# Experts' first bias as one fp32r product for tiles 1 to 3, and the last tile summed and stored in two halves

## The edit

Tiles 1 to 3 multiply the bias in fp32r: `b1` is loaded twice, into rows 0 to 7 and 32 to 39; ScalarE rounds all of it into `b1_hl`, and GpSimd replaces rows 32 to 63 by the remainder. The mask's index row repeats every 32 columns, so that the transposed mask has its ones in row e and again in row 32 + e, and one product adds both parts. The masks of tiles 1 to 3 go to an fp32r buffer, and tile 0 keeps its fp32 product, now of 32 rows. For the last tile, each half of 128 positions gets its own residual and its own store, and for the second half the experts 0 to 3 are summed and added before the last `select1`, and the experts 4 to 7 with the second bias after it.

```diff
+            for row_of in (0, 32):
+                sp.dma_start(b1[row_of:row_of + E, :], W["L1_ffn_b1"]).then_inc(s_small.sem, 16)
...
-            for b in range(B):
+            for b in range(B - 1):
                 sp.wait_ge(d_xD.sem, b + 1)
                 sp.dma_start(out_v[b], x_of(b)).then_inc(s_out.sem, 16)
-            sp.wait_ge(s_out.sem, 16 * B)
+            for t in range(TQ):
+                sp.wait_ge(d_xD.sem, B + t)
+                sp.dma_start(out_v[B - 1][:, t, :], x_of(B - 1)[:, t, :]).then_inc(s_out.sem, 16)
+            sp.wait_ge(s_out.sem, 16 * (B + 1))
...
-            pool.iota(iota_col[:, :], [[1, P]], base=0, channel_multiplier=0, allow_small_or_imprecise_dtypes=True)
+            pool.iota(iota_col[:, :].rearrange("p (a c) -> p a c", c=32), [[0, 4], [1, 32]], base=0, channel_multiplier=0, allow_small_or_imprecise_dtypes=True)
...
+            pool.wait_ge(a_b1H.sem, 1)
+            pool.tensor_tensor(b1_hl[32:64, :], b1[32:64, :], b1_hl[32:64, :], ALU.subtract).then_inc(g_b1L.sem, 1)
+            pool.wait_ge(g_b1L.sem, 1)
...
-                copy(maskT[:, i % 2, :], bank(HEAD_BANK[i])[:, 0:NQ]).then_inc(a_mT.sem, 1)
+                copy(maskT[:, :] if i == 0 else maskT_r[:, i % 2, :], bank(HEAD_BANK[i])[:, 0:NQ]).then_inc(a_mT.sem, 1)
...
             bias_out(0)
             w1_high(0)
+            act.wait_ge(g_fold.sem, G1)
+            copy(b1_hl[:, :], b1[:, :]).then_inc(a_b1H.sem, 1)
...
+            def residual_tile(t):
+                dve.wait_ge(d_y.sem, d_y.after(B - 1, t + 1))
+                return dve.scalar_tensor_tensor(out=x_of(B - 1)[:, t, :], in0=ysum[:, t, :], scalar=G_F1,
+                                                in1=x_of(B - 1)[:, t, :], op0=ALU.mult, op1=ALU.add)
+
+            def sum_half(n):
+                dve.wait_ge(d_sel.sem, d_sel.after(B - 1, 3 + n))
+                at = slice(4 * n, 4 + (E - 3) * n)
+                return dve.tensor_reduce(ysum[:, 1, :], sel[:, 1, at, :].rearrange("p e d -> p d e"), AX, ALU.add)
...
                 summed1(i, 0)
+                if i == B - 1:
+                    residual_tile(0).then_inc(d_xD.sem, 1)
                 select1(i, 1, 0)
+                if i == B - 1:
+                    dve.wait_ge(d_y.sem, d_y.after(i, 1))
+                    sum_half(0).then_inc(d_y.sem, 1)
+                    step(residual_tile(1))
                 select1(i, 1, 1)
-                summed1(i, 1)
-                residual_d(i)
+                if i == B - 1:
+                    own()
+                    then(sum_half(1))
+                    residual_tile(1).then_inc(d_xD.sem, 1)
+                else:
+                    summed1(i, 1)
+                    residual_d(i)
...
-                ins = mm(o, b1[:, c * P:(c + 1) * P], maskT[:, i % 2, :], False, True)
+                if i == 0:
+                    ins = mm(o, b1[0:32, c * P:(c + 1) * P], maskT[0:32, :], False, True)
+                else:
+                    if i == 1 and c == 0:
+                        pe.wait_ge(g_b1L.sem, 1)
+                    ins = mm(o, b1_hl[:, c * P:(c + 1) * P], maskT_r[:, i % 2, :], False, True)
```

More of the change, by code:

```diff
@@ L217, in flamingo @@
         xT_l = area.take("xT_l", [P, 2, NQ], F32R)
+        b1_hl = area.take("b1_hl", [P, F], F32R)
+        maskT_r = area.take("maskT_r", [P, 2, NQ], F32R)
         w2_h = Area(nc, at_kv, SBUF_END).take("w2_h", [P, FC, E * P], F32R)
@@ L226, in flamingo @@
         w1_l = area.take("w1_l", [P, E, F], F32R)
-        maskT = wt0[:, :, :].rearrange("p (k t) d -> p k (t d)", k=2)
+        maskT = wt0[:, 0:2, :].rearrange("p t d -> p (t d)")
         ps = ctx.enter_context(nc.psum_tensor("ps", [P, 8 * BANK], F32))
@@ L302, in flamingo @@
         d_y, d_xD = signal("d_y", 2), signal("d_xD")
+        a_b1H, g_b1L = signal("a_b1H"), signal("g_b1L")
         d_step, g_step = signal("d_step"), signal("g_step")
@@ L452, in _ @@
                 sp.dma_start(to, of).then_inc(s_small.sem, 16)
-            sp.dma_start(b1[0:E, :], W["L1_ffn_b1"]).then_inc(s_small.sem, 16)
+            for row_of in (0, 32):
+                sp.dma_start(b1[row_of:row_of + E, :], W["L1_ffn_b1"]).then_inc(s_small.sem, 16)
             def maxima_row(q):
@@ L738, in _ @@
             stack_k(2)
-            act.wait_ge(s_small.sem, 16 * (SMALL_LOADS + 1))
+            act.wait_ge(s_small.sem, 16 * (SMALL_LOADS + 2))
             act.activation(gates[:, :], gates_raw[:, :], ACT.Tanh).then_inc(a_tanh.sem, 1)
@@ L1116, in bias0 @@
                 if b == 0:
-                    dve.wait_ge(s_small.sem, 16 * (SMALL_LOADS + 1))
+                    dve.wait_ge(s_small.sem, 16 * (SMALL_LOADS + 2))
                     dve.wait_ge(a_tanh.sem, 1)
@@ L2302, in bias1 @@
                 for t in range(TQ):
-                    ins = mm(tok(bank(7), t), maskT[:, i % 2, t * P:(t + 1) * P], b2[:, :])
+                    mask = maskT[:, t * P:(t + 1) * P] if i == 0 else maskT_r[:, i % 2, t * P:(t + 1) * P].bitcast(F32)
+                    ins = mm(tok(bank(7), t), mask, b2[:, :])
                 ins.then_inc(e_b2.sem, 1)
```

## The computation

```python
def _L1_ffn_ref(x, gate_w, gate_b, W1, b1, W2, b2):
    ...
    logits = jnp.einsum('bld,de->ble', x, gate_w) + gate_b
    probs = jax.nn.softmax(logits, axis=1)
    idx = jnp.argmax(probs, axis=-1)
    out = jnp.zeros_like(x)
    for e in range(N_EXP):
        h = jax.nn.gelu(jnp.einsum('bld,df->blf', x, W1[e]) + b1[e], approximate=False)
        y = jnp.einsum('blf,fd->bld', h, W2[e]) + b2[e]
        out = out + jnp.where((idx == e)[..., None], y, jnp.float32(0.0))
    return out
x = x + jnp.tanh(g_ffn[1]) * _L1_ffn_ref(_layernorm(x, axis=-1), ...)
```

## Baseline

| | before |
|---|---|
| median of 3 runs, us | 772.16 (771.71 to 776.33) |
| the profiled execution's own time, us | 771.72 |
| span of its profile, us | 769.9 |
| TensorE busy, us (share of the span) | 714.0 (93%) |
| VectorE busy, us | 556.1 (72%) |
| ScalarE busy, us | 358.8 (47%) |
| GpSimd busy, us | 336.1 (44%) |
| mean granted TensorE clock | 0.989 |

### Its profile

One profiled execution on the slowest core, in us unless ns is written; L12 is line 12 of the kernel. 1 busy time (PEld: TensorE's weight loads), 2 busy tenths in 40 slices (PEclk: granted clock), 3 DMA queues, 4 the chain that ended last, 5 costly groups with the idle time before them and its releaser, 6 DMA issues.

```text
span 769.9 us, 14495 instructions
## 1 busy us (share of the span) xinstructions
PE 714.0 (93%) x5654; PEld 532.2 (69%) x5654; DVE 556.1 (72%) x1086; ACT 358.8 (47%) x530; POOL 336.1 (44%) x420
## 2 busy tenths in 40 slices
PE   6689999999999888999999999999999989999995
PEld 5566666657787765767676676766777656887794
DVE  5768887773888867886658767688866787678444
ACT  3666767664433454545535454454544544120300
POOL 4375344310444206566655656556575573100000
PEclk9799999999999999999999999999999999999999
DMA  8100000001400040000000000000000000000000
GB/s 182 15 1 2 2 1 2 3 1 66 155 1 1 0 110 1 2 1 1 2 1 2 1 1 2 1 2 1 3 1 1 2 1 1 1 8 1 8 8 7
DMA packets 25554, 11.57 MB, mean 15 GB/s; under 512 B 11832, under 2 KB 24200, under 8 KB 25360
## 3 DMA queue, kind: packets, MB, share of 16 engines
q1 hardware_dynamic: 24480, 10.59, 5.4%
q10 hardware_dynamic: 1008, 0.07, 0.1%
HBM read 10.06 MB, written 0.52 MB: 14 GB/s over the span
## 4 chain that ended last, share of the span: by engine, by line
PE 73%; DVE 19%; issue 4%; ACT 3%; DMA 1%; SPq 0%; DVEq 0%; ACTq 0%
PE ps L1703 70%; DVE o L1429 2%; DVE mx L1099 2%; ACT v L604 1%; PE ps L1714 1%; DVE pmax L1413 1%; DVE exm L1295 1%; DVE ysum L1562 1%; DVE pmax L1416 1%; DVE kql L1404 1%; DMA raw<-in_L_xattn_Wproj_dram 1%; DVE rs_t L976 1%; DVE cn L1366 1%; PE ps L1807 1%; DVE xnC L1210 1%
## 5 line engine op out<-in xcount | busy, mean ns | idle before, releaser
L844 ACT ACTIVATE p<-ps 128x1024 f32<-128x1024 f32 x96 | 96.3, 1025 | 130.7 <-PE ps L1703 130.7
L579 POOL TENSOR_TENSOR acc<-p 128x256 f32<-128x256 f32 x128 | 92.9, 757 | 99.1 <-ACT p L844 99.1
L1703 PE MATMUL ps<-p,v 128*64 128x256 f32 (+1 forms) x1280 | 130.2, 386 | 1.8 <-DVE o L1430 1.3
L1703 PE MATMUL ps<-kqh 64*128 64x256 f32 (+1 forms) x640 | 105.5, 365 | 10.7 <-ACT v L604 4.6
L585 POOL TENSOR_TENSOR acc<-acc,p 128x256 f32<-128x256 f32 x128 | 89.7, 733 | 49.5 <-ACT p L844 49.5
L1413 DVE TENSOR_REDUCE pmax<-ps 128x2 f32<-128x1024 f32 x64 | 78.2, 1222 | 36.0 <-PE ps L1703 34.9
L1099 DVE TENSOR_REDUCE mx<-ps 128x1 bf16<-128x512 f32 x128 | 82.4, 687 | 24.9 <-PE ps L1703 24.2
L1703 PEld LDWEIGHTS ps<-p,v 128*64 128x64 f32 (+1 forms) x1280 | 63.3, 125 | 50.8 <-issue 18.8
L534 POOL TENSOR_SCALAR q<-qst,rmask 128x256 fp32r<-128x256 f32 x64 | 58.9, 940 | 58.2 <-ACT qst L604 58.2
L1703 PEld LDWEIGHTS ps<-kqh 64*128 64x128 f32 x640 | 59.1, 191 | 36.0 <-issue 29.4
L708 ACT ACTIVATE p<-ps 128x1024 f32<-128x1024 f32 x64 | 65.5, 1026 | 23.1 <-PE ps L1703 21.4
(11 more groups left out here) (285 smaller groups left out, 1584.4 us busy)
## 6 DMA issues: line engine op xcount, KB each, us to landing
w<-in_L_ffn_W_dram SPq DMA_DIRECT2D x1, 2048.0 KB, 13.6
wt<-in_L_ffn_W_dram SPq DMA_DIRECT2D x4, 512.0 KB, 6.2
ctx_all<-in_ctx_dram SPq DMA_DIRECT2D x4, 256.0 KB, 5.2
raw_kv<-in_L_xattn_Wkv_dram SPq DMA_DIRECT2D x1, 1024.0 KB, 5.0
raw<-in_L_ffn_B_dram SPq DMA_DIRECT2D x9, 64.0 KB
xr<-in_x_dram SPq DMA_DIRECT2D x4, 128.0 KB, 3.8
raw_q<-in_L_xattn_Wq_dram SPq DMA_DIRECT2D x1, 512.0 KB, 5.9
wout<-in_L_xattn_Wout_dram SPq DMA_DIRECT2D x1, 512.0 KB, 7.2
```

Of the source, the lines that this page charges most:

```text
L579: ins = pool.tensor_tensor(acc1[:, at], p1[:, s, 0, at], p1[:, s, 1, at], ALU.add)
L844: act.activation(p1[:, g % 2, u, :], bank(2 * (n % 2), 2), ACT.Exp, scale=SCALE1).then_inc(a_exp1.sem, 1)
L1703: return pe.matmul(o, lhsT, rhs, start=start, stop=stop)
```

## Timing with the edit

About level: a run takes 0.35% less time than it did.

The changed kernel takes 771.4 us (median of 20 runs), the kernel before, timed again beside it, 774.1 us (20 runs). The ratio is 0.9965 with a 95% interval of 0.9952 to 0.9979: 1.6 to 3.7 us faster, by the medians 2.7 us. Two of the 20 runs of the changed kernel took 1137 and 1353 us; the ratio leaves them out, and the median of the other 18 is 771.1 us. The profiled executions took 771.72 us before and 768.43 us after, with spans of 769.9 and 766.4 us.

The account below looks back on a forecast made before the run. TensorE's stream was taken to bound the second layer's experts, with a serial tail behind its last product. Bias products 3.1 plus tail 1.1 minus added work 0.1 gave 4.1 us, 772.2 to 768.1 us, range 766.5 to 770.3.

Parts of the forecast that it names:

- The tail: Serial end behind TensorE's last product: last sum 2.09 to 1.16 us, residual 0.48 to about 0.28, 1.1 us off.
- The fp32r bias products: TensorE's stream in tiles 1 to 3: each bias product 0.43 to 0.12 us, ten counting, 3.1 us saved.
- The two that don't count: Chunk 0 in tiles 1 and 2: the gate product already waits 0.27 us for ScalarE's xTD, so savings become waiting.
- The early half-sum: Last tile: this part of the sum should just fit before the last select.
- the added work: One rounding copy on ScalarE, one subtraction on GpSimd, one small load, on engines with slack: 0 to 0.3 us.
- The way to the other side: Second b1 load and copy delay start and tile 0 hand-over about 2 us each, VectorE waits eat bias gain: 773.5 us.
- TensorE's waits are tenths of a microsecond: Second layer's experts: TensorE waits only this little, so its stream sets the time.

## Review

### Why the prediction was partly right and partly wrong

**The measured outcome and its cause.** The kernel became 0.35% faster (ratio 0.9965, 0.9952 to 0.9979). The main cause is that ten of the twelve bias products that went to fp32r (four chunks in each of tiles 1 to 3) leave TensorE's stream shorter by 0.30 us each: from tile 1's gate product to tile 3's second gelu, 67.76 us became 64.79, 2.97 us less. With these products alone, tile 0 and the tail as before, the kernel was 0.9951 (0.9931 to 0.9971) of the time before; from tile 0's second gelu to tile 3's it took 85.55 us against 88.51. The tail gave 1.2 us more. Against both stand 1.28 us that were lost in tile 0 and just behind it, which the prediction did not have.

**The fp32r bias products: right.** It was forecast that an fp32 bias product takes 0.43 us of the stream and an fp32r one 0.12, and that ten of them count, 3.1 us in all. Measured were 0.12 us and 2.97 us. The Trainium skill, in "FP8 and Floating Point Precision", TensorE Precision Notes, says that true fp32 makes four passes through the array. The trace's 0.43 against 0.12 us, a factor of 3.6, is close to that.

**The two that don't count: right.** In tiles 1 and 2 the gate product behind chunk 0 waits for ScalarE, and its wait was to grow by what chunk 0 wins. It grew from 0.27 to 0.59 us in both tiles. With these two products back in fp32 the wait was 0.27 us again, and from tile 0's second gelu to tile 3's the kernel took 85.72 us against 85.70.

**The tail: right.** It was forecast that the last tile's second half, with half of its sum taken early, ends 1.1 us sooner; 1.20 us were measured (from the last select to the end, 5.54 to 4.34 us). The estimate of the last sum by size, 1.16 us, met 1.23; half the columns of the residual, 0.28, met 0.35. Both came out a little long, and the last store made up for them: it was issued at 764.50 with 1.9 us to the end, where 2.2 were forecast to stay. The early half-sum did fit: the last select starts 13.26 us behind tile 3's second gelu, 13.29 before. In the kernel before with the tail's change alone, 5.54 us became 4.38.

**The step that failed: the added work.** The prediction counted as added only the copy on ScalarE, the subtraction on GpSimd and the small load, "0 to 0.3 us", and put 0.1 us into its sum. It had no term for the one edit of TensorE's stream outside tiles 1 to 3: tile 0's four bias products were cut from 128 rows to 32. That edit cost 1.28 us in place of nothing. With that edit alone in the kernel before, tile 0, from its first hidden product to its mask transposes, grew from 16.49 to 17.70 us and the kernel was 1.0021 (1.0006 to 1.0037) of the time before; with the 128-row product put back into the changed kernel, tile 0 was at 16.49 us again, with the copy and the subtraction still there. Issued twice in a row, the 32-row product added only 0.42 us the second time, so what costs is the change of row count: on the average of the four, 0.30 us for going there and coming back. They are not alike: the one ahead of the gate product cost 0.19 us, the other three 0.34 each.

The Trainium skill, in "TensorEngine Tiling (Array Packing)", Key Properties, says that changing the tiling mode, not just the tile, drains TensorE. Under Tiling Modes the page lists a mode of 32 rows. The trace agrees with such a rule: the weight loader stands 0.33 us ahead of the 32-row load and 0.33 us behind it, and both loads start only with their products. That the cost comes with the change of row count is shown by the runs; that it is this drain is the likely reading, as no row of the trace names the mode.

**The way to the other side: it did not come.** The prediction feared that the second load of `b1` and the added copy hold back the start and the hand-over to tile 0 by about 2 us each, and that later waits take back the bias gain. In the profile after, tile 0's first hidden product starts at 645.29 us, 0.58 earlier than before. The copy takes 0.61 us on ScalarE and moves tile 0's xTD, which the gate product reads, from 0.44 to 0.95 us behind that product, but with the 128-row product put back tile 0 took 16.49 us as before, copy and subtraction in place. The ten products' gain came through, 2.97 us. The reading that TensorE's waits are tenths of a microsecond had one exception, 2.12 us ahead of tile 3's second product; it stands in both kernels and changed nothing in the sum.

**The level.** Of the 3.3 us between 768.1 us forecast and 771.4 measured, 1.9 us is the level: the forecast started from a median of three runs, 772.16 us, and over 20 runs the kernel before takes 774.1. That is chance in the three runs and no step of the reasoning. In ratios the forecast was 768.1 / 772.2 = 0.9947, outside the measured interval. The 1.2 us of tile 0, 0.0016 of the time, taken off the forecast gain give 0.9963. The forecast range, 766.5 to 770.3 us, is 0.9927 to 0.9976 as a ratio to 772.16, and the measured 0.9965 lies inside it: either the level (768.1 + 1.9 = 770.0) or tile 0's cost (768.1 + 1.3 = 769.4) alone would have stayed in the range, and both together left it. That the kernel stays within 1% was right.

### What to carry to other kernels

In this dense stream of TensorE products, an operand sliced from 128 rows to 32 was no saving and cost 0.30 us more than the full one: look in the diff for every product whose row count differs from its neighbours'. Keep all rows and let zeros stand in the unused ones (here a second index row for one tile did that, and tile 0 was back at 16.49 us), or put the short products side by side, so that the way in and out is paid once, as it was for two in a row here. And before a saving is counted n times, look at what follows each of the n places: where the engine waits just behind, the saving becomes a longer wait.

### What the runs showed of the hardware that was not expected

**A quarter of the rows, half as long again.** An fp32 product of 256 columns takes 0.43 us of the stream on 128 rows. On 32 rows between 128-row neighbours it pushes the next product out by 0.63 us, and the 16 records between two bias products take 3.65 us (658.72 to 662.37) where they took 3.45 (658.48 to 661.93): part of the cost shows ahead of the product and behind it. Only fp32 products and the change between 128 and 32 rows were tried; what other row counts and types cost was not.

**Single runs differ by more than the change gives, in part by the clock.** The 20 runs of the kernel before spread from 771.6 to 777.3 us. In the profile before TensorE fell to its lower level near 295 us and came back 3 us later. Windows of that trace: the stretch, its length, the busy time of TensorE, its weight loads, VectorE, ScalarE and GpSimd, the granted clock, and the DMA engines' busy share and GB/s.

```profile
293.00:294.50 1.50, 0.85 (x5) 0.36 (x3) 1.42 (x9) 0.98 (x2) 1.50 (x3) 1.00 0.00 0
294.50:296.00 1.50, 1.28 (x3) 0.73 (x3) 0.16 (x1) 0.00 (x0) 1.42 (x2) 0.62 0.00 0
296.00:298.00 2.00, 2.00 (x15) 1.61 (x16) 0.96 (x1) 0.60 (x1) 0.14 (x1) 0.50 0.00 0
298.00:300.00 2.00, 2.00 (x27) 1.58 (x24) 0.44 (x2) 1.38 (x2) 0.00 (x0) 0.93 0.04 8
```

0.50 is the 1.2 GHz level, 1.00 the 2.4 GHz one. Ahead of the fall TensorE had stood 1.06 us for max_cols and 0.87 us for kql. In the profile after, the clock was 1.00 all over 290 to 300 us and had fallen elsewhere, to 0.50 in 46 to 48 us, behind a stand of 2.36 us. This is where most of the 0.58 us at the start of stretch A arises: followed product by product, TensorE is 0.2 us ahead of the profile before at 28 us, 0.8 us behind it at 60 us, 0.9 us behind at 290 us and 0.6 us ahead at 300 us. A third place is the wait of 2.12 us ahead of tile 3's second product. There the clock held in the profiles of before and after, and fell in that of the kernel with the tail alone. Timeline of TensorE in the latter:

```profile
753.94 0.47 PE L1727 MATMUL ps<-w_h,hid_h 128*128 128x512 f32 x1 [2.12 <-issue]
754.25 0.40 PE L1727 MATMUL ps<-w_l,hid_h 128*128 128x512 f32 x1
754.49 0.39 PE L1727 MATMUL ps<-w_h,hid_l 128*128 128x512 f32 x1
...
757.07 0.63 PE L1727 MATMUL ps<-w_l,hid_h 128*128 128x512 f32 x1
757.50 0.63 PE L1727 MATMUL ps<-w_h,hid_l 128*128 128x512 f32 x1
```

Starts that were 0.24 us apart (754.25 to 754.49), 0.23 on the average, are 0.43 us apart at the lower level. From tile 3's second gelu to the end it was 19.24 us there, against 17.60 in the changed kernel with the same tail: 1.6 us more. In the changed kernel with tile 0's product back on 128 rows it was 19.26 us and with chunk 0 back in fp32 19.29 us, at the same kind of fall.

The clock is not all of it. From a TensorE product at 300.04 us to tile 0's first hidden product, all of it ahead of the changed instructions, the profile before took 345.83 us and that with tile 0's product back on 128 rows 347.87 us, at a granted clock of 1.00 in both. In three places the latter's VectorE took 0.60 us for a 128x4 `max_cols` that took 0.18 before: it started 0.15 to 0.16 us behind GpSimd's `acc` there and 0.01 to 0.02 us ahead of it before, and TensorE came 0.7 us later each time. So the whole times of single runs differ by as much as was to be measured, and the stretches between events of the trace carry the verdicts here. Why a stand of 2 us is followed by a fall in one execution and not in another, these runs don't tell.
